# Decoder layer: one order of work per engine in place of a shared step table with fixed lags

### What is the reference?

```python
xn = _layernorm(x)
x = x + attn_branch(xn) + ffn_branch(xn)

# ffn_branch: four layers, 16 query heads, 4 key heads, head size 64
for l in range(4):
    h = _rms(x, ln1_w[l])
    q, k, v = h @ wq[l], h @ wk[l], h @ wv[l]      # then rotary positions on q and k
    scores = q @ k.T / 8 + causal_bias
    x = clip(x + softmax(scores) @ v @ wo[l], -100, 100)
    h = _rms(x, ln2_w[l])
    probs = softmax(h @ wr[l])                      # 8 experts, the best two, shares renormalised
    out = 0
    for e in range(8):
        out += comb[e] * ((silu(h @ wg[l, e]) * (h @ wu[l, e])) @ wd[l, e])
    x = clip(x + out, -100, 100)
```

### What does the change do?

One table of half steps is replaced by one string per engine. Each letter is the next piece of work of its kind on that engine, in the order of its kind: for TensorE `S` score, `M` mix, `G` gate, `U` up, `D` down, small letters the units (`k` key, `q` query, `v` value, `c` coarse, `m` maxima, `o` output and return, `d` denominators, `n` norm, `t` turn, `w` router); for VectorE `c` a coarse unit's maxima, `a` an addition of probabilities, `C` cosines, `l` the low part, `Q` squares, `N` the normalisation, `g` the gated product, `W` the weighted additions of one expert, `o` the return's addition, `t` the rest of a turn, `p` a part of the routing, `K` the clip; for ScalarE `e` an exponential, `h` the high part, `T` the copy of a finished pair, `R` a root, `i` a SiLU, `x` the router's exponential. The pieces themselves are the same. Three waits are added: the gated product's first two on VectorE's additions, the weighted additions on the routing, a split on the gate product. Loads of experts are issued in the order of `SYNC`.

```diff
+NEXT_UNITS = (("norm", 2, 0), ("norm", 2, 1), ("key", 4, 0), ("query", 32), ("value", 4, 0), ("query", 33), ("value", 4, 1), ("query", 34),
+              *(("coarse", 32, qb, 1) for qb in range(4)), ("coarse", 33, 0, 1), ("maxima", 32),
+              *(("coarse", 33, qb, 1) for qb in range(1, 4)), ("maxima", 33), *(("coarse", 34, qb, 1) for qb in range(4)), ("maxima", 34))
 
 
...
+SYNC = (
+    "rrerrrrmrmremremmrrmmrmrmremrrmrrmrmrrmrmrrrmrrmmrmrrmmrrmrmmmrrmmrmmepeeeeeerereerermemm"
 )
-
-
-def schedule():
+TENSOR = (
+    "SqkSqSMSqkcMScMqScvcSMcSvdmcMMScqcSMmMdcScMcSqSccMMcdcSMmccSMqSMmcSdMccqScMScdSmMcScccSMqccMdMSmccSMScMcSdMMco"
+    "McScdSMcSoMmScMSccoSMMcScMcoMSccdkScoMcSMSMmcSqcccMMScSMcSMcScMdcScqSMMmMccSMcScSMSMmcqccdcSMcScqScSMMMScMmnMc"
+    "cnSSMccSdScMcSkMccScqSMqSccMSMMmccScMdMvcSqcMSMmcSkMcSMMccSvMSMmccSdSMqScMSMcSMcSMSMcSMqMSmdMccSMScoSkmcSMMcSc"
+    "vokSdMMMSoSqMSMdcSqomcSccMqvoSmMScMcdcMcSqdSccMMSMmccScMcSqcMdcSMmcScMcSqdMmcSMcScMMSccdSqmcMcScMccSdScqMMSccM"
+    "SdMSomcSoSMMMccSoScMMoSocMMScdScMtScMtSmcMMccScScMSMccSMdScMSMmScMcqccScMMScqScMScdSMmcScMMwccSSMccSScMcSdMSMq"
+    "mcMMSMMSccMScSSccMdScMScMMSmcMSMccScMScMcScMSdScMMSmMSMSMMSoooSdSMMSUSMMSGMMMdGUGDUoDoGUGDDUGttUGDDUGwUGDGUDGU"
+    "DGUDGUDUGDGUGDUDGUDUDGUGDUnnDkqGqUvGUvDqGDUGDDcUcGUcGDcUGcDmUcGDcUcGDmUcGcDUGcDGcUDUDGUDDm"
+)
+VECTOR = (
+    "CaCCclcalccCcaCacllCccllcacacCcccclaCcacCaclacccacalccccCccacClcacccaacccaacacaalcccacccacaocaCcccaccaCalccaca"
+    "cacalccacCacQcclccccaNCcacCaaaccallccacaccCccaCaccCacacaclcclcaaCaccCacalalccCcacaacclaaaaCaccccacaclalCClaala"
+    "caCccCcoalccacCclCcaclccaccaccacCcclCclcaacccacacccccaCacaaCclcQlaaalcNccaoaacaccctactccaccaacacacaccccCcacaca"
+    "cClcacapacacclcacpcaacapccaCacaclccacaacaccaccacacacaaaaaaaaaagggWogQNgWgWtgtgpgWgpgWgpgWggWggWKQgNgWgCCgCWlgC"
+    "lcgcWcglclcgWcgcgcWcgccgWgcgWgWK"
+)
+GPSIMD = (
+    "kksskkakskasskksaaokkakaksoakaokskkaakoskakokkasakoaskkaoaaokkaakaaaaokaakasksaaakaaakksoaaoaakaaskakaskoaakas"
+    "kaaasaaskaokksaaasaaakakaskaaaoksakakkkaakskaoakskosakaksokkakaoksaakkosakokkaksakoakksoakkaakosaksaaakkaaoaka"
+    "akaakaaaoakaokkaaasakokasakaaaakaaakokaaswaakaokaakaakaaakkoaaaaaokkakaawowwwwwwwwwwwssswsww"
+)
+SCALAR = (
+    "eqekeheqqhkeTqehvevmehdehTehmqdeeTeqhdeTmeqehmdeTeqehdmeeeTqhdemeTedeTeedehemeeTeoedekeemeqeehTehedeemqeeeTmhq"
+    "eRdeeeeeqmhnneTheedeekeqeeqehmTedhvehqemekeThevemehdeqeeeeTeehmqeedehekmeevTkeTedheheqedqmoevTqehmedeThqdehemT"
+    "eeqhdeTmeeqhdemTeedehqmTeedeTeqeehemedRheTeoeedetemteeeTeeedemeqeTeqeheedmeeeheexeTdemeqeeeehTeedmeeeeTeeedeme"
+    "eeTeeedeeiTidioiiRittiixiiiiiiiiiiRninkqivqviihqihiihhmiiimiiiim"
+)
+
+
+def units_by_letter():
 
 
     elsewhere = set(late_units()) | {("key", 0, 0), *(("query", h) for h in range(3)), *(("value", 0, i) for i in range(2)),
                                      *(unit for h in range(3) for unit in coarse_units(h) + [("maxima", h)])}
-    left = {letter: [] for letter in KINDS.values()}
-    for _, _, unit in wanted():
-        if unit not in elsewhere:
-            left[KINDS[unit[0]]].append(unit)
-    at = [[[left[letter].pop(0) for letter in part] for part in step.split(",")] for step in PLACES.split(" ")]
-    assert not any(left.values()) and len(at) == STEP_COUNT
-    return at
+    units = {letter: [] for letter in UNIT_LETTERS.values()}
+    for unit in [unit for _, _, unit in wanted() if unit not in elsewhere] + late_units() + next_units():
+        units[UNIT_LETTERS[unit[0]]].append(unit)
+    return units
...
+            visit, ropes, rows = iter(range(len(VISITS))), iter([u for u in plan.units if u in plan.ropes]), iter([u for u in plan.units if u[0] == "maxima"])
+            for letter in SYNC:
+                if letter == "e":
+                    v = next(visit)
+                    if v >= WRING:
+                        sp.wait_ge(m.s_down_unit, FCH * (v - WRING + 1))
+                    load_expert(sp, m, d, layer, v)
+                elif letter == "p" and not last:
+
+                    sp.wait_ge(m.s_unit, LAST_PROJECTION + 1)
+                    sp.wait_ge(m.s_hT, 2)
+                    load_projections(sp, m, d, layer + 1)
+                elif letter in ("r", "m"):
+                    transfers(sp, m, plan, islice(ropes if letter == "r" else rows, 1))
...
-            picks = [Picks(dve, m, b) for b in range(BATCH)]
-            for s in range(STEP_COUNT + ADD_LAG):
-                if 0 <= s - ADD_LAG < STEP_COUNT and STEPS[s - ADD_LAG][1] > 0:
-                    add(s - ADD_LAG)
-                if s == norm_step - NORM_LEAD:
-                    squares(dve, m, group["attention"], 1)
-                if s == norm_step - 2:
-                    normal(dve, m, group["attention"], 1)
-                if s == turn_step - NORM_LEAD:
-
-                    dve.wait_ge(m.s_unit, place["norm", 1, 1] + 1)
-                    dve.wait_ge(m.s_sum, 4)
-                    squares(dve, m, group["moe0"], 0)
-                if s == turn_step - 2:
-                    normal(dve, m, group["moe0"], 0)
-                for n in units_at(s, 0):
-                    vector_unit(dve, m, plan, n)
-                for r in ropes_at(s - LOW_LAG):
-                    low(dve, m, plan, r)
-                for r in ropes_at(s - COS_LAG):
-                    cosines(dve, m, plan, r)
-                for n in units_at(s, 1):
-                    vector_unit(dve, m, plan, n)
-                for n in units_at(s - 2):
-                    if MAIN_UNITS[n][0] == "turn":
-                        split_rest(dve, m, plan, n)
-                if s == router_step + 1:
-                    picks[0].differences(plan)
-                if s == router_step + ROUTE_LAGS[1]:
-                    picks[0].largest()
-                if s == router_step + ROUTE_LAGS[2]:
-                    picks[0].shares()
-
...
+            ropes, groups = len(plan.ropes), len(NORMED) - last
+            picks, chosen = [Picks(dve, m, b) for b in range(BATCH)], iter([(b, k) for b in range(BATCH) for k in range(3)])
+            left = one_by_one(plan, lambda unit: unit[0] in ("coarse", "return", "turn"))
+            adds = iter([s for s in range(STEP_COUNT) if STEPS[s][1] > 0])
+            cosine, rest, square, norm = (iter(range(n)) for n in (ropes, ropes, groups, groups))
+            gate, visit, clipped = iter(range(PARTS_OF_MOE)), iter(range(len(VISITS))), iter(range(BATCH))
+            for letter in VECTOR:
+                if letter == "a":
+                    add(next(adds))
+                elif letter in ("c", "o"):
+                    for n in islice(left[letter], 1):
+                        vector_unit(dve, m, plan, n)
+                elif letter == "C":
+                    for r in islice(cosine, 1):
+                        cosines(dve, m, plan, r)
+                elif letter == "l":
+                    for r in islice(rest, 1):
+                        low(dve, m, plan, r)
+                elif letter == "Q":
+                    for g in islice(square, 1):
+                        squares_of(g)
+                elif letter == "N":
+                    for g in islice(norm, 1):
+                        normal(dve, m, g, NORMED[g])
...
-            for s in range(STEP_COUNT + MIX_LAG):
-                if s < STEP_COUNT:
-                    exponentials(s)
-                for r in ropes_at(s - HIGH_LAG):
-                    high(act, m, plan, r)
-                for n in units_at(s):
-                    scalar_unit(act, m, plan, n)
-                if s == norm_step - 4:
-                    root(act, m, group["attention"], 1)
-                if s == turn_step - 4:
-                    root(act, m, group["moe0"], 0)
-                if s == router_step + ROUTE_LAGS[0]:
-                    router_exponentials(act, m, 0)
-                if s - MIX_LAG in LAST_STEPS:
-                    take(LAST_STEPS.index(s - MIX_LAG))
-
...
-            for s in range(STEP_COUNT + MIX_LAG - 1):
-                if s < STEP_COUNT:
-                    score(s)
-                for n in units_at(s, 0):
-                    tensor_unit(pe, m, plan, n)
-                if s >= MIX_LAG:
-                    mix(s - MIX_LAG)
-                for n in units_at(s, 1):
-                    tensor_unit(pe, m, plan, n)
-
...
-            def beside(i, slot):
-                for unit in PE_LATE.get((i, slot), ()):
-                    if unit[0] == "denominators":
-                        pe.wait_ge(m.s_taken, LAYER_PAIRS)
-                    tensor_unit(pe, m, plan, place[unit])
-                for unit in () if last else PE_NEXT.get((i, slot), ()):
-                    tensor_unit(pe, m, plan, place[unit])
-
-            for i in range(PARTS_OF_MOE):
-                gate(i)
-                if i == 0:
-                    mix(STEP_COUNT - 1)
-                beside(i, 0)
-                up(i)
-                beside(i, 1)
-                if i:
-                    down(i - 1)
```

(163 more changed lines are left out.)

80 lines of the change are left out of this document (11 added, 69 removed).

### What did one profiled run look like?

One profiled execution on the slowest core, in us unless ns is written; L12 is line 12 of the kernel. 1 busy time (PEld: TensorE's weight loads), 2 busy tenths in 40 slices (PEclk: granted clock), 3 DMA queues, 4 the chain that ended last, 5 costly groups with the idle time before them and its releaser, 6 DMA issues. The chain is left out here.

```text
span 3307.9 us, 53082 instructions
## 1 busy us (share of the span) xinstructions
PE 2987.9 (90%) x18216; PEld 1649.2 (50%) x18216; DVE 2235.6 (68%) x4574; ACT 1638.2 (50%) x2175; POOL 1589.4 (48%) x1618
## 2 busy tenths in 40 slices
PE   6776775999999899999999989999989999999998
PEld 3213212444445774444447754444458644444487
DVE  7436334787786566797785657978856578878654
ACT  3793792545554325555544335555543254555531
POOL 0000003767766127587663346777642276776611
PEclk9898896999999998999999999999999999999999
DMA  2000002001100112001000110010001200110011
GB/s 59 2 5 8 2 5 75 18 17 30 27 8 14 38 33 60 16 24 30 11 17 25 47 52 18 20 30 17 11 20 48 56 21 17 29 25 11 4 38 46
DMA packets 87080, 85.40 MB, mean 26 GB/s; under 512 B 17824, under 2 KB 64032, under 8 KB 86816
## 3 DMA queue, kind: packets, MB, share of 16 engines
q1 hardware_dynamic: 86816, 82.02, 9.6%
HBM read 36.35 MB, written 2.10 MB: 12 GB/s over the span
## 5 line engine op out<-in xcount | busy, mean ns | idle before, releaser
L1102 ACT ACTIVATE probs<-banks 128x1024 f32<-128x1024 f32 (+1 forms) x512 | 496.1, 969 | 464.2 <-PE banks L1203 393.2
L1022 POOL TENSOR_TENSOR prob_sum<-prob_sum,probs 128x512 f32<-128x512 f32 (+2 forms) x512 | 596.4, 1165 | 16.2 <-POOL prob_sum L1022 15.6
L888 DVE TENSOR_TENSOR prob_sum<-prob_sum,probs 128x512 f32<-128x512 f32 (+2 forms) x512 | 493.2, 963 | 124.8 <-PE banks L1223 49.1
L1223 PE MATMUL banks<-probs,values 128*64 128x512 f32 (+3 forms) x2560 | 497.4, 485 | 0.0
L528 DVE TENSOR_REDUCE earlier<-banks 128x1 f32<-128x512 f32 x512 | 328.5, 682 | 131.3 <-PE banks L730 131.1
L1029 POOL TENSOR_TENSOR mixed<-mixed,recip 128x512 f32<-128x512 f32 x128 | 178.5, 1394 | 390.7 <-ACT recip L626 385.4
L730 PE MATMUL banks<-k_hi,q_hi 64*128 64x512 f32 (+3 forms) x1536 | 288.3, 395 | 44.9 <-ACT q_hi L503 16.2
L530 DVE CUSTOM_DVE_ANT_0 unused<-banks,causal 128x128 f32<-128x128 f32 (+3 forms) x512 | 229.8, 485 | 140.9 <-PE banks L730 131.4
L1193 PE MATMUL banks<-q_hi,k_hi 64*128 64x512 f32 (+2 forms) x1536 | 293.3, 404 | 34.8 <-PEq L401 15.2
L487 POOL TENSOR_TENSOR swapped<-swapped,sin 128x512 f32<-128x512 f32 x160 | 223.7, 1398 | 207.0 <-DMA swapped<-raw 206.8
L932 DVE TENSOR_TENSOR probs<-banks,mixed 128x1024 f32<-128x1024 f32 x128 | 156.7, 1224 | 246.3 <-ACT mixed L1127 118.0
(11 more groups left out here) (186 smaller groups left out, 5029.6 us busy)
## 6 DMA issues: line engine op xcount, KB each, us to landing
swapped<-raw SPq DMA_DIRECT2D x640, 64.0 KB, 2.0
wgu<-in_wg_dram SPq DMA_DIRECT2D x64, 128.0 KB, 2.1
wgu<-in_wu_dram SPq DMA_DIRECT2D x64, 128.0 KB, 2.3
wd<-in_wd_dram SPq DMA_DIRECT2D x64, 128.0 KB, 2.3
shift<-maxrow SPq DMA_DIRECT2D x256, 2.0 KB
wq<-in_wq_pairs_dram SPq DMA_DIRECT2D x4, 512.0 KB, 3.6
wo<-in_wo_pairs_dram SPq DMA_DIRECT2D x4, 512.0 KB, 3.7
mixed<-in_x_dram SPq DMA_DIRECT2D x2, 512.0 KB, 5.1
```

The costliest lines, as they stand in the source:

```text
L888: dve.tensor_tensor(to, to, m.probs[s % PROBS][:, 0, column:column + HALF - q0], ALU.add).then_inc(m.s_add_v, 1)
L1022: pool.tensor_tensor(to, to, m.probs[s % PROBS][:, 1, column:column + HALF - q0], ALU.add).then_inc(m.s_add_p, 1)
L1102: act.activation(to[:, :, q0:HALF], scores[:, :].rearrange("p (k q) -> p k q", k=2)[:, :, q0:HALF], ACT.Exp, scale=1.0 / math.sqrt(HD)).th ...
L1223: mm = pe.matmul(heads[i * HD:(i + 1) * HD, q0:HALF], m.values[k_slot(kh)][:, (kt + x) % 4, g * HD:(g + 1) * HD], probs[:, i, column:colum ...
```

### How fast was the old version?

| | us |
|---|---|
| median of 3 runs | 3309.83 |
| lowest, highest | 3306.83, 3311.1 |
| the profiled execution, its own time | 3309.81 |
| span of the profile | 3307.9 |
| TensorE matmul busy | 2987.9 (90%) |
| VectorE busy | 2235.6 (68%) |
| ScalarE busy | 1638.2 (50%) |
| GpSimd busy | 1589.4 (48%) |

### What was expected?

TensorE was taken to set the pace. Per layer, 8 to 9 us at the experts' start plus 5 in attention, less 1 at the boundary, gave about 12, 48 in all: 3262 us, between 3220 and 3303.

### Faster or slower?

The edit cost 0.51% of the run time.

| | before | after |
|---|---|---|
| median, us (6 runs each) | 3306.45 | 3324.62 |
| lowest to highest | 3298.98 to 3311.10 | 3318.80 to 3330.03 |
| profiled execution, its span | 3309.81, 3307.9 | 3330.03, 3327.6 |

The ratio is 1.0051, with a 95% interval from 1.0040 to 1.0061: the change makes the kernel 0.5% slower, some 18 us. TensorE does the same work as before (it is busy 2984.3 us against 2987.9).

The account below looks back on a forecast made before the run.

Parts of the forecast that it names:

- That TensorE sets the pace: In the four decoder layers TensorE is busy 664.9 of 700 us; only idle time and lower-clock time can change.
- The wait at the start of the experts: TensorE's 6.2 us wait for the second batch's normalised rows goes almost whole; with the slow stretch behind, 8 to 9 us per layer.
- finer interleaving: In attention, where TensorE waits for VectorE's row maxima, it recovers a third of 15.2 us idle, 5 us per layer.
- The clock: Where the experts begin, the granted clock is 0.86; most of the loss, up to 3.5 us per layer, goes.
- The boundary: Around the layer boundary idle time stays; the last maxima transpose, now behind the last down product, may cost 1 us.
- The strongest way to the other side: Adjacent scores wait about 1.3 us for an exponential; 15 pairs per layer, net 8 us per layer slower, 3342 us; slower 0.14.

### Why was the prediction wrong?

The prediction was 3262 us, 48 us faster; the kernel takes 3324.6 us, 18 us slower than the 3306.5 before. What decides is attention: with the attention orders of all engines put back, and the experts' new orders kept, the kernel took 3272.1 us, so the new attention orders cost 52.5 us. In them TensorE stands idle 48 us longer by the traces, mostly before scores that follow too closely on one another and before mixes whose masks GpSimd brings late.

**That TensorE sets the pace and only idle time, or time at a lower clock, can change** held. It is busy for the same time in both kernels to 4 us.

**The wait at the start of the experts goes, 8 to 9 us per layer.** This held, in mechanism and nearly in size. VectorE normalises right behind the squares, the transposes wait 0.3 us where they waited 6.2, and the granted clock of the stretch is 1.00 in place of 0.86. With the experts' orders alone changed, the part behind the last score is 8.6 to 8.8 us shorter in the first three layers and 6.2 in the last, and the kernel is 35 us faster than before.

**In attention finer interleaving recovers a third of 15.2 us, 5 us per layer.** This is the step that failed, by its sign. TensorE's idle time in attention grew by 48 us in four layers and did not fall by 20. (The 15.2 us left out the start of attention; from the first score to the last TensorE was idle 21.1 us in the second layer, and 30.1 after.) The step was argued from the largest sums, the waits for row maxima, and these did shrink, from 26.9 to 13.1 us in four layers, or 3.4 us per layer. What was left out is what the new strings do to two waits that had been small under the old table:

- Scores. The old table had at least one mix or unit between two scores, and only one in 11 places; the new order has one in 23 places and none in 4. The next score waits for the exponential of the last: 43.6 us in place of 13.9. A run that only moved six mixes and coarse units in between shows that this costs time: waits of scores fell by 9.5 us and the time by 10 us, to 3314.4.
- Mixes. GpSimd's string puts sines and additions ahead of masks, and sines wait for their transfer: masks start 2.0 us behind their exponential in place of 1.0, and mixes wait 32.1 us for them in place of 1.7. Most of that, 27 us, stands at mixes that keep the two scores of lag of the old table. Masks first on GpSimd was no cure: these waits went, but the rotations came later, the exponentials behind them too, and the kernel took 3355.9 us. How much GpSimd and VectorE have to do matters: with GpSimd's additions cut short, which leaves the sums incomplete, the changed kernel gained 40 us and the kernel before 19, and the waits for masks fell to 11.3 us.

**The clock.** The prediction counted clock time only where the experts begin, up to 3.5 us per layer. It was got back there: the share of the clock that was withheld behind the last score comes to 3.4 us per layer before and 0.2 to 0.6 after. In attention it grew, from 25 to 41 us in four layers in the profiled runs. But part of that falls on idle time, and TensorE's busy time in attention, the product that moved left out, grew by only 3 us. So little of the loss is the clock's.

**The boundary costs 1 us.** It costs nothing: from TensorE's last piece of a layer to the first score of the next it is 3.8 us after and 3.9 before.

**The strongest way to the other side** was that scores next to each other wait 1.3 us each for an exponential, at 15 pairs per layer, for 3342 us. It named a right mechanism, nearly at the right price and with the wrong count. There are 4 pairs per layer with nothing between, at 1.1 us each: 18 of the 38 us that the waits of all scores grew by in four layers (57.9 against 19.6). Pairs with one piece between add 12 us, the others 8. It did not name the late masks. The chance of 0.14 for slower was too low: the letter strings were there to be counted, and a string read for the experts' part was not read for attention.

What stays open is how the loss of 52.5 us splits. About 10 us are shown to be score spacing at six places, and about 21 us go away with GpSimd's shorter additions; the two can overlap. In the traces the added idle time of 48 us is about 38 before scores and 30 before mixes that wait for masks, less 14 for row maxima and about 6 for smaller waits; that split is read from the traces and was not tested, and which engine's new order is to blame is not known.

### What carries over to other kernels?

A schedule with fixed lags looks wasteful where one chain waits, but it also held the short hand-offs here at a distance. When each engine gets an order of its own, count in the new orders, before anything is timed, how many pieces stand between each producer's and each consumer's piece, and compare the counts with the old ones: here the four pairs of scores with nothing between, against none, carried 18 of the 38 us added before scores. A count does not show everything: most of the time lost before mixes was lost at an unchanged distance. Reorder stage by stage and time each stage alone: the experts' orders were a gain of 1.1%, hidden under a loss of 1.6% in attention.

An engine that is not the busiest is not free: GpSimd is busy 345.7 of 500 us in attention, 69%, and TensorE still waits for it. A queue in order turns a wait for one transfer into a wait for all that stands behind it, so a piece whose input comes by DMA is put where nobody needs the piece behind it soon.

### What did the runs show of the hardware?

VectorE's additions run faster when GpSimd adds less beside them. VectorE's row for the additions of probabilities in the changed kernel, whole and then with GpSimd's additions cut to 64 columns (VectorE's work is the same in both):

```profile
L895 DVE TENSOR_TENSOR prob_sum<-prob_sum,probs 128x512 f32<-128x512 f32 (+2 forms) x512 | 494.7, 967 | 123.3 <-ACT probs L1064 52.0 <-PE banks L1149 33.2 <-POOL probs L983 26.4
```

```profile
L895 DVE TENSOR_TENSOR prob_sum<-prob_sum,probs 128x512 f32<-128x512 f32 (+2 forms) x512 | 387.0, 757 | 135.8 <-ACT probs L1064 53.1 <-POOL probs L983 39.7 <-PE banks L1149 31.2
```

967 ns became 757 ns, 22% less, and in the kernel before 963 became 739. The row maxima from PSUM (one input, `TENSOR_REDUCE`) kept their 683 and 684 ns. The Trainium skill, "SBUF — State Buffer", section "Who interferes with whom", says that a VectorE instruction with two SBUF inputs contends with a GpSimd instruction that reads SBUF, and that a reduction does not contend. Both agree with these rows.

The granted clock falls for short times in attention. Two rows of the third layer after the change, and behind them one of the second:

```profile
2100.00:2125.00 25.00, 20.08 (x125) 10.27 (x123) 18.85 (x34) 10.79 (x15) 17.95 (x15) 0.93 0.06 14
...
2275.00:2300.00 25.00, 21.60 (x135) 10.62 (x133) 17.02 (x37) 11.58 (x17) 14.64 (x18) 0.93 0.10 23
```

```profile
1400.00:1425.00 25.00, 19.72 (x124) 9.33 (x122) 23.27 (x40) 12.04 (x19) 20.24 (x18) 1.00 0.09 22
```

TensorE is idle 4.9 and 3.4 us of 25 in the first two, and part of each runs at 1.2 in place of 2.4 GHz: 0.07 of 25 us is at most 1.7 us more. In the third it is idle 5.3 us and keeps the full clock, so the idle time of a row alone does not tell whether the clock falls.
